# Layer 2's causal mask: bf16 matmuls onto the scores in place of GpSimd's selection on the probabilities

**Profile.** One profiled execution on the slowest core, in us unless ns is written; L12 is line 12 of the kernel. 1 busy time (PEld: TensorE's weight loads), 2 busy tenths in 40 slices (PEclk: granted clock), 3 DMA queues, 4 the chain that ended last, 5 costly groups with the idle time before them and its releaser, 6 DMA issues. The chain is left out here.

```text
span 5878.8 us, 73229 instructions
## 1 busy us (share of the span) xinstructions
PE 5267.8 (90%) x28002; PEld 2835.2 (48%) x28002; DVE 3004.5 (51%) x6282; ACT 2224.0 (38%) x3896; POOL 1000.2 (17%) x1428
## 2 busy tenths in 40 slices
PE   6998799997998899999979978887889967998999
PEld 2454444443554455555543345554434346885443
DVE  4664633334775555555535546665755433445442
ACT  2332254442443444444434335551133212434443
POOL 1221100001222233333330024441000000000000
PEclk9998999997998999999989989997689968999999
DMA  2000000000000000000000000000000000000000
GB/s 76 1 1 1 1 0 1 0 1 17 1 1 1 1 1 1 1 1 1 1 17 1 1 35 1 1 1 1 1 1 1 18 29 1 1 1 1 1 1 15
DMA packets 9879, 34.57 MB, mean 6 GB/s; under 512 B 1196, under 2 KB 6828, under 8 KB 8516
## 3 DMA queue, kind: packets, MB, share of 16 engines
q1 hardware_dynamic: 8784, 28.17, 1.3%
q10 hardware_dynamic: 756, 1.80, 0.1%
HBM read 27.87 MB, written 2.10 MB: 5 GB/s over the span
## 5 line engine op out<-in xcount | busy, mean ns | idle before, releaser
L2887 PE MATMUL expert_sum<-hidden,L_ffn_weights 128*128 128x512 f32 (+1 forms) x1600 | 839.3, 612 | 1.5 <-DVE hidden L3055 1.4
L3055 DVE TENSOR_TENSOR hidden<-hidden,weight_wide 128x512 f32<-128x512 f32 (+1 forms) x736 | 501.3, 690 | 627.8 <-ACT hidden L2970 582.6
L2970 ACT ACTIVATE hidden<-hidden_up,L_ffn_weights 128x512 f32<-128x512 f32 x576 | 395.3, 687 | 590.6 <-PE hidden_up L2868 590.5
L2868 PE MATMUL hidden_up<-tokens_T,L_ffn_weights 128*128 128x512 f32 x1152 | 587.6, 598 | 0.9 <-ACT hidden L2970 0.9
L2887 PEld LDWEIGHTS expert_sum<-hidden,L_ffn_weights 128*128 128x128 f32 (+1 forms) x1600 | 280.8, 190 | 309.4 <-issue 282.6
L2868 PEld LDWEIGHTS hidden_up<-tokens_T,L_ffn_weights 128*128 128x128 f32 x1152 | 220.6, 193 | 274.6 <-issue 248.2
L2073 ACT ACTIVATE probs_T<-scores_T 128x1024 f32<-128x1024 f32 (+1 forms) x256 | 236.0, 922 | 279.4 <-PE scores_T L2061 278.4
L786 ACT ACTIVATE probs_T<-scores_T 128x1536 f32<-128x1536 f32 x128 | 185.7, 1451 | 396.1 <-PE scores_T L768 396.1
L3043 DVE TENSOR_TENSOR hidden<-hidden_up,gate 128x512 f32<-128x512 f32 (+1 forms) x224 | 154.5, 690 | 315.3 <-ACT gate L2965 314.7
L718 DVE TENSOR_REDUCE negmax<-work 128x4 f32<-128x1024 f32 (+1 forms) x192 | 233.2, 1218 | 137.2 <-PE work L709 137.0
L2113 PE MATMUL values<-probs_T,V 128*64 128x256 f32 (+1 forms) x2048 | 251.5, 366 | 50.6 <-ACT attn_out_T L2142 48.9
(11 more groups left out here) (444 smaller groups left out, 9517.5 us busy)
## 6 DMA issues: line engine op xcount, KB each, us to landing
L_ffn_weights<-L_ffn_weights_dram SPq DMA_DIRECT2D x1, 5244.0 KB, 17.3
L_ffn_weights<-L_ffn_weights_dram SPq DMA_DIRECT2D x1, 4184.0 KB, 17.6
L_ffn_weights<-L_ffn_weights_dram SPq DMA_DIRECT2D x1, 3108.0 KB, 14.5
L_ffn_weights<-L_ffn_weights_dram SPq DMA_DIRECT2D x1, 2276.0 KB, 8.3
L_xattn_weights<-L_xattn_weights_dram SPq DMA_DIRECT2D x1, 2124.0 KB, 8.2
L_xattn_weights<-L_xattn_weights_dram SPq DMA_DIRECT2D x1, 2115.0 KB, 7.7
out_dram<-X SPq DMA_DIRECT2D x1, 2048.0 KB, 8.7
L_attn_weights<-L_attn_weights_dram SPq DMA_DIRECT2D x1, 1184.5 KB, 5.3
```

Of the source, the lines that this page charges most:

```text
L2868: nc.tensor.matmul(m.up_banks[j % 4][0:x.rows, :], x.up, mine, start=True, stop=True).then_inc(sem.hidden_full, 1)
L2887: nc.tensor.matmul(m.y_banks[g % 2][:, :], x.down, hidden[0:x.rows, j % RING, :], start=c == 0 and down_bias is None, stop=c == N - 1).the ...
L2970: nc.scalar.activation(hidden[0:x.rows, j % RING, :], m.up_banks[j % 4][0:x.rows, :], x.act, bias=0.0 if x.bias is None else x.bias).then_ ...
L3055: nc.vector.tensor_tensor(own, own, wide[0:x.rows, n % 3, :], ALU.mult).then_inc(sem.scaled, 1)
```

**Starting point.**

| quantity | value |
|---|---|
| time, median of 3 runs | 5868.64 us (5863.0 to 5894.31) |
| profiled execution, its own time | 5880.57 us |
| profiled execution, span | 5878.8 us |
| TensorE busy | 5267.8 us (90%) |
| VectorE busy | 3004.5 us (51%) |
| ScalarE busy | 2224.0 us (38%) |
| GpSimd busy | 1000.2 us (17%) |
| GpSimd's selection (L2083) | 128 times, median 640 ns, first at 3454.6 us, last at 3999.1 us |
| from 3700 to 3800 us: TensorE, VectorE, ScalarE, GpSimd busy | 88.31, 61.76, 50.57, 44.91 us |
| granted TensorE clock from 3490 to 4000 us | 1.00 |

**Computes.**

```python
def _L2_attn_ref(x, g1, Wq, Wkv, Wout, g2):
    xn = layernorm(x, g1)
    q = xn @ Wq.T
    kv = xn @ Wkv.T
    k, v = (kv[..., :DIM_HEAD], kv[..., DIM_HEAD:])
    q = q.reshape(b, n, HEADS, DIM_HEAD).transpose(0, 2, 1, 3)
    q = q * SCALE
    q, k = (l2norm(q), l2norm(k))
    q, k = (q * srt, k * srt)
    sim = jnp.einsum('bhid,bjd->bhij', q, k)
    causal_mask = jnp.triu(jnp.ones((n, n), dtype=bool), 1)
    sim = jnp.where(causal_mask, max_neg, sim)
    attn = jax.nn.softmax(sim.astype(jnp.float32), axis=-1).astype(sim.dtype)
    out = jnp.einsum('bhij,bjd->bhid', attn, v)
    out = out.transpose(0, 2, 1, 3).reshape(b, n, HEADS * DIM_HEAD)
    out = out @ Wout.T
    return layernorm(out, g2)
```

**Patch.** In the causal case, the two diagonal blocks of each head get a mask added while they are still scores in PSUM. `mask_cols` holds 0 where the key is not behind the query and -1e30 elsewhere, in bf16; a matmul with the bf16 identity as its weights adds it to both blocks of one head (2 x 128 columns), one matmul for each of the two heads of a pair. It comes behind the score matmuls and before the signal to ScalarE. GpSimd's selection on the probabilities and the semaphore between it and GpSimd's addition are gone, and the value matmuls wait for the exponential itself.

```diff
@@ pe_scores
                                         self.QT[self.half(a), bi, p, q0:q0 + nq], start=not self.ctx and x == 0,
-                                        stop=x == 1)
+                                        stop=x == 1 and not self.causal)
+        for a in range(2 if self.causal else 0):
+            diagonal = m.st_bank[:, a, :].rearrange("p (b c) -> p b c", b=2)[:, :, 0:P]
+            last = nc.tensor.matmul(diagonal, m.identb[:, :], m.mask_cols[:, :].unsqueeze(1).broadcast_to([P, 2, P]),
+                                    start=False, stop=True)
         last.then_inc(m.sem.st_full, 1)
@@ pool_probs
         if self.causal:
-            diagonal = PT.rearrange("p a (b c) -> p a b c", b=2)[:, :, :, 0:P]
-            nc.gpsimd.affine_select(diagonal, diagonal, [[0, 2], [0, 2], [1, P]], ALU.is_ge, 0.0, base=0,
-                                    channel_multiplier=-1).then_inc(m.sem.masked, 1)
-            pool.wait_ge(m.sem.masked, n + 1)
             nc.gpsimd.tensor_tensor(PT[:, :, S + P:2 * S], PT[:, :, P:S], PT[:, :, S:S + P], ALU.add
                                     ).then_inc(m.sem.pad_ready, 1)
             return
@@ pe_values
-        pe.wait_ge(m.sem.masked if self.causal else m.sem.exp_done, n + 1)
+        pe.wait_ge(m.sem.exp_done, n + 1)
```

**Effect.** Change in run time: +0.29%.

| | before | changed |
|---|---|---|
| time, median of 20 runs each, on the same chip | 5881.39 us (5862.33 to 5908.25) | 5899.42 us (5876.47 to 5918.95) |
| ratio, 95% interval | 1 | 1.0029 [1.0016, 1.0042] |
| profiled execution, span | 5878.8 us | 5877.2 us |

The change makes the kernel slower by 0.29%, 17 us of 5881 (9 to 25 by the interval). A second comparison on another chip, which is among the experiments, gives 1.0025 [1.0008, 1.0042].

What follows compares the result with a forecast made beforehand. TensorE was taken to bound layer 2's self-attention; some 70 paying pairs at 0.25 to 0.33 us make 17 to 23 us, the selection's removal about nothing, giving 5890 us, a loss of some 0.35%, range 5871 to 5913.

Steps and rivals of the forecast that it cites:

- What bounds the stage, and that TensorE pays: Layer 2's self-attention: TensorE bounds it, busy 88 to 89 us in each 100, and two added matmuls a pair cost 17 to 23 us.
- waits for ScalarE's copy of the pair before's values swallow the mask in about half of the pairs: Before the value matmuls: TensorE waits in 55 of 114 pairs, 0.78 us each, swallowing the delay; some 70 pairs pay.
- The other side that it named: Waits swallow nothing, as ScalarE's chain starts from TensorE's delayed results: 128 x 0.33 = 42 us, 5911 us; chance of slower 0.35.
- a paying pair pays 0.25 to 0.33 us: Two mask matmuls before the exponential: 0.33 us in an earlier cross-attention, perhaps 0.25 without the drain; 70 pairs, 17 to 23 us.
- the selection was worth nothing: GpSimd's selection, median 0.64 us a pair: removal credited with about nothing, since value matmuls start straight behind TensorE's projections.

**Why the prediction was near, with one term too large and one left out.**

**The cause.** The kernel became slower by 0.29% (ratio 1.0029, 95% interval 1.0016 to 1.0042; 17 us) because the mask moved onto TensorE, which sets the pace in most of this stage. In the trace one sequence takes 35.34 us in place of 34.79, and the stage 8.6 us more over 15 sequences, the same in two profiles of each kernel. A sequence's work is laid out in ten steps, called ticks, and two things happened in them. In ticks 0, 1, 5 and 6 TensorE pays for the mask matmuls: 0.32, 0.13, 0.13 and 0.17 us, 0.75 us together, and just as much when the selection is left in place. In ticks 7 to 9 VectorE sets the pace, and they got 0.20 us shorter, because without the selection GpSimd holds VectorE up less. Each half was also measured alone. With the mask matmuls added and the selection left in place a sequence takes 35.65 us (0.86 more), and with the selection taken away and no mask at all 34.27 us (0.52 less). The two do not simply add, since both act on ticks 7 to 9: without the mask the removal gives back 0.51 us there, beside it 0.31.

**What bounds the stage, and that TensorE pays: right in the main.** The forecast was a small loss, 5890 us on a base of 5868.64, 0.36%. With the mask added twice a sequence takes 36.24 us: more TensorE time is more time. Only in ticks 7 to 9 does TensorE wait for VectorE, 0.55 us before and 0.40 us with the change, ahead of a transpose of the next sequence's keys.

**That waits for ScalarE's copy of the pair before's values swallow the mask in about half of the pairs: right.** Before, TensorE waited 0.30, 1.29, 0.99 and 0.49 us ahead of the value matmuls in ticks 2, 3, 4 and 7 of each sequence; with the mask these are 0, 0.97, 0.67 and 0 us. Ticks 2 to 4 are as long as before (4.87, 4.02, 3.84 us), and in tick 7 the delay does not reach the last pair's value matmuls, which start 3.33 us behind tick 7's scores in place of 3.39. So four of the eight pairs pay nothing on TensorE; the prediction had 58 of 128. The other side that it named, that the waits swallow nothing and the time becomes 5911 us, did not come.

**That a paying pair pays 0.25 to 0.33 us: too much.** The four that pay grew by 0.19 us on average; 64 such pairs make 12 us in place of 17 to 23. The price was taken from another stage, from the start of such a pair of matmuls to the next instruction. In ticks 1 and 5 the two matmuls take 0.23 us, with a full-array matmul behind them, and that follower lost 0.10 us directly behind the score matmuls (1.98 us for four projections, 1.88 behind the mask), which it no longer loses: 0.13 us is left. In tick 6 the follower had lost 0.06 us, and 0.17 is left. Only tick 0, where the next scores wait for the exponential of these, pays 0.32 us. The Trainium skill's page "TensorEngine Tiling (Array Packing)", under Key Properties, says that a change of tiling mode drains TensorE. This trace agrees: from the first mask matmul, on the full array, to the next start it is 0.32 us where value matmuls on half of the columns follow (tick 7), and 0.23 us where the next matmul stays on the full array.

**That the selection was worth nothing: wrong, and this was the missing term.** The prediction looked at whether TensorE waited for the selected probabilities, and found that it did not. That was true: with no mask at all and the selection kept on a spare tile that nobody waits for, a sequence still takes 34.77 us, as before. But the selection costs 0.52 us a sequence by another way, GpSimd's work beside VectorE's. Behind tick 7's scores VectorE finishes the sequence before with a product and a sum, then scales the next sequence's keys, which TensorE transposes. The product starts 2.2 us behind these scores, just when GpSimd takes up that pair's probabilities. Before, the product met the selection and the sum met GpSimd's addition: 0.77 and 0.83 us. With the change the product meets the addition and the sum meets nothing: 0.97 and 0.42 us. With neither selection nor mask they took 0.66 and 0.42 us, because the addition had started earlier. The transpose starts 4.81, 4.61 and 4.29 us behind the scores in these three kernels, and ticks 7 to 9 last 5.82, 5.62 and 5.31 us. The Trainium skill's page "SBUF — State Buffer", under "Who interferes with whom", states that VectorE and GpSimd share a pair of ports, that a VectorE instruction with two inputs in SBUF contends for it with a GpSimd instruction that reads SBUF, and that the pair is an exclusive lock. These runs agree: where GpSimd's operation had started first, VectorE's ended 0.27 to 0.29 us behind it in all six kernels, and where VectorE's started first or GpSimd was idle it took 0.42 us. A second such meeting, of VectorE's normalisations in tick 6, delays ScalarE's copy, for which TensorE waited 0.49 us in tick 7. That wait does not explain the price: with mask and selection both it is gone, and ticks 7 to 9 are the longest, 5.93 us. Only where there is no mask does the earlier copy count, since it lets GpSimd start 0.20 us earlier.

**What the sum makes.** Inside the stage the loss was 8.6 us, half or less of the 17 to 23 us that the prediction summed up: 0.75 us less 0.20 in each sequence. That the measured loss, 17 us (9 to 25), came so near to the forecast's 21 is therefore partly luck. The 8 us between the stage and the measured time are not explained: a second comparison gave 15 us (5 to 25) with the same 8.6 us in the stage, and the time up to the stage, with the same code, varied by 17 us between two profiles of the kernel before, as the granted clock did (0.87 and 0.82 from 1200 to 1500 us). Whether all of the rest is such scatter stays open.

**What to carry to other kernels.**

An operation that nobody waits for may still be on the path: look at what runs beside it on the engine that it shares memory ports with, and follow that engine's order to the next wait of the bound engine. Then follow the bound engine on to the end of the iteration: the wait of 0.49 us that went away in tick 7 with the change was worth nothing by itself, since a later wait in the same sequence ended last. Price a matmul from a place with the same neighbours in its tiling, since its follower may give back a part. For a change of a few tenths of a per cent, compare a marker that comes once in each iteration: it repeated to 0.1 us here, while whole executions of one kernel scattered by 46 us.

**What the runs showed of the hardware.**

GpSimd's and VectorE's operations held each other up. VectorE's product or sum of 256 f32 elements a partition took 0.42 us where it started first or GpSimd was idle, and 0.66 to 0.97 us where a GpSimd operation had started before it; then it ended 0.27 to 0.29 us after GpSimd's. Two normalisations of 128 elements a partition took 0.60, 1.00 or 1.46 us with none, one or two GpSimd operations beside them, and GpSimd's selection of 0.64 us took up to 1.34 us, beside a VectorE product of 1.23 us that had started first.

Two mask matmuls of 256 bf16 columns on the full array took 0.23 us to the next start where that was a matmul on the full array, and 0.32 us where it was one on 64 columns.
